# Attention scores from two float32r parts on half of the array's rows instead of three bfloat16 parts

### Which function is being tuned?

```python
def causal_attention(x):                       # 4 sequences: units 0 to 3, kind "A"
    q, k, v = heads(x @ Wq + bq), heads(x @ Wk + bk), heads(x @ Wv + bv)
    scores = einsum("bhqd,bhkd->bhqk", q, k) / 8 ** 0.5
    probs = softmax(where(causal, scores, -inf))
    return einsum("bhqk,bhkd->bhqd", probs, v) @ Wmix + bmix

def encoder_layer(x, w):                       # 4 x 2 experts: units 4 to 11, kind "B"
    x = layernorm(x + attention(x, w))         # same heads, no mask
    return layernorm(x + relu(x @ w.lin1) @ w.lin2)
```

### What does the change do?

q and k are split into two parts of type float32r: ScalarE writes the first part as float32r, one subtraction gives the second. Four pairs of parts make 32 rows; one row of ones serves the row scores, and the maximum in two parts makes rows 33 and 34 for the key scores. Groups 0 and 1 lie on partitions 0 to 63, groups 2 and 3 on 64 to 127. The row score of each slot is issued directly behind its key score. The mask product becomes two products of 64 rows each. The scratch in DRAM is float32, and the transpose of the maxima is float32.

```diff
-PARTS = 3
-KROWS = PARTS * PARTS * HD
+PARTS = 2
+HALF = 64
+PROD = PARTS * PARTS * HD
+KROWS = PROD + 1
...
-        (10, 2, "k"), (11, 2, "q2"), (12, 2, "scrq"), (12, 2, "k2"), (13, 2, "scrk"),
+        (10, 2, "k"), (12, 2, "scrq"), (13, 2, "scrk"),
-        (2, 0, "loadB"), (6, 0, "q"), (7, 0, "k"), (8, 2, "q2"), (9, 2, "k2"),
+        (2, 0, "loadB"), (6, 0, "q"), (7, 0, "k"),
...
-TENSOR_ORDER = (("T0",), ("T1", "S0", "S1", "T2", "P"), ("S2",), ("T3", "S3"))
+TENSOR_ORDER = (("T0", "S0"), ("T1", "S1", "P"), ("T2", "S2"), ("T3", "S3"))
...
-        kstk = sb("kstk", [P, NQ * NJ, S], BF16)
-        qstk = sb("qstk", [P, NQ * NJ, S], BF16)
+        kstk = sb("kstk", [P, 2 * NJ, S], F32R)
+        qstk = sb("qstk", [P, 2 * NJ, S], F32R)
...
-        q_r = sb("q_r", [P, S])
-        k_r = sb("k_r", [P, S])
-        q_parts = sb("q_parts", [P, PARTS, S], BF16)
-        k_parts = sb("k_parts", [P, PARTS, S], BF16)
+        q_hi = sb("q_hi", [P, S], F32R)
+        k_hi = sb("k_hi", [P, S], F32R)
+        q_lo = sb("q_lo", [P, S])
+        k_lo = sb("k_lo", [P, S])
-        max_r = sb("max_r", [P, 2, NJ, T])
-        max_parts = sb("max_parts", [P, 2, PARTS, NJ, T], BF16)
-        off_rows = sb("off_rows", [PARTS * NJ * T, 2, P], BF16)
+        max_parts = sb("max_parts", [P, 2, PARTS, NJ, T])
+        off_rows = sb("off_rows", [PARTS * NJ * T, 2, P])
...
         def hT_of(v):
             return h_T[:, (v if v < NA else (v - NA) // TOPK) % 2, :]
+
+        def rows_of(g, first, end):
+
+            return slice(HALF * (g // 2) + first, HALF * (g // 2) + end)
+
+        def slots_of(g):
+            return slice(NJ * (g % 2), NJ * (g % 2) + NJ)
         def tokens(a):
             return a.rearrange("(t p) d -> p t d", p=P)
...
                 if g == (2 if v == 0 else 0):
                     sp.wait_ge(scr_out, (v + 1) * LOADS["scr"] * DMA)
                 for dst, src in ((qstk, q_rows), (kstk, k_rows)):
-                    sp.dma_start(dst[0:KROWS, NJ * g:NJ * g + NJ, :], src[v % 2, g // 2, g % 2]).then_inc(stk_in[g], DMA)
+                    sp.dma_start(dst[rows_of(g, 0, PROD), slots_of(g), :].bitcast(F32), src[v % 2, g // 2, g % 2])\
+                      .then_inc(stk_in[g], DMA)
             def load_off(b, v, g):
                 evicted(sp, b.u, f"off{g}")
-                sp.dma_start(qstk[KROWS:KALL, NJ * g:NJ * g + NJ, :], off_rows[:, g % 2, :]).then_inc(off_in[g], DMA)
-
-            def store_parts(b, name, dram, parts):
+                sp.dma_start(qstk[rows_of(g, KROWS, KALL), slots_of(g), :].bitcast(F32), off_rows[:, g % 2, :])\
+                  .then_inc(off_in[g], DMA)
+
+            def store_parts(b, name, dram, hi, lo):
                 v = b.u + 2
                 for g in range(NQ):
...
         @block.gpsimd
         def _(pool):
-            chain = Chain(pool, setup_pool, 7, 0)
+            chain = Chain(pool, setup_pool, 13, 0)
             nc.gpsimd.memset(ones_row[:, :], 1.0)
             chain.link(nc.gpsimd.memset(id_f[:, :], 0.0))
             chain.link(nc.gpsimd.memset(zeros[:, :], 0.0))
             chain.link(nc.gpsimd.affine_select(out=id_f[:, :], in_=id_f[:, :], compare_op=ALU.not_equal, fill=1.0,
                                                base=0, pattern=[[-1, P]], channel_multiplier=1))
-            chain.link(nc.gpsimd.tensor_copy(id_b[:, :], id_f[:, :]))
+            for c in range(2):
+                for rows, first in ((P, HALF * c - HALF), (HALF, HALF * c)):
+                    chain.link(nc.gpsimd.affine_select(
+                        out=id_2[0:rows, c, :], in_=zeros[0:rows, :], compare_op=ALU.not_equal, fill=1.0,
+                        base=first, pattern=[[-1, P]], channel_multiplier=1))
+                    chain.link(nc.gpsimd.affine_select(
+                        out=mask_k[0:rows, c, :], in_=zeros[0:rows, :], compare_op=ALU.is_ge, fill=MASKED,
+                        base=-first, pattern=[[1, P]], channel_multiplier=-1))
...
                 q = g % 2
                 pool.wait_ge(max_done, n)
-                chain = Chain(pool, parts_chain, 3, unit * NQ + g)
-                first, rest = max_parts[:, q, 0, :, :], max_r[:, q, :, :]
-                chain.link(nc.gpsimd.tensor_copy(first, neg_max[:, q, :, :]))
-                chain.link(pool_tt(rest, neg_max[:, q, :, :], first, ALU.subtract))
-                chain.link(nc.gpsimd.tensor_copy(max_parts[:, q, 1, :, :], rest))
+                chain = Chain(pool, parts_chain, 1, unit * NQ + g)
+                first = max_parts[:, q, 0, :, :]
+                chain.link(nc.gpsimd.tensor_copy(first.bitcast(F32R), neg_max[:, q, :, :]))
                 chain.end()
-                pool_tt(max_parts[:, q, 2, :, :], rest, max_parts[:, q, 1, :, :], ALU.subtract).then_inc(parts_ready, 1)
+                pool_tt(max_parts[:, q, 1, :, :], neg_max[:, q, :, :], first, ALU.subtract).then_inc(parts_ready, 1)
             def rsqrt(i, unit):
...
                 elif name == "nm1":
                     normalise(0, u + 2, x_n, x_in)
                     if u == -2:
-                        nc.gpsimd.memset(kstk[:, :, :].bitcast(F32), TWO_ONES).then_inc(kones_made, 1)
+                        nc.gpsimd.memset(qstk[:, :, :].bitcast(F32), 0.0)
+                        nc.gpsimd.memset(kstk[:, :, :].bitcast(F32), 1.0).then_inc(kones_made, 1)
                 elif u == -2:
                     return
                 elif name in ("q", "k"):
-                    full, rest, parts = (q_f, q_r, q_parts) if name == "q" else (k_f, k_r, k_parts)
+                    whole, hi, lo = (q_f, q_hi, q_lo) if name == "q" else (k_f, k_hi, k_lo)
                     evicted(pool, u, name)
-                    pool_tt(rest[:, :], full[:, :], parts[:, 0, :], ALU.subtract).then_inc(rest_ready[name], 1)
-                elif name in ("q2", "k2"):
-                    rest, parts = (q_r, q_parts) if name == "q2" else (k_r, k_parts)
-                    wait(pool, part_ready[name[0]], u + 3)
-                    pool_tt(parts[:, 2, :], rest[:, :], parts[:, 1, :], ALU.subtract).then_inc(split[name[0]], 1)
+                    pool_tt(lo[:, :], whole[:, :], hi[:, :].bitcast(F32), ALU.subtract).then_inc(split[name], 1)
                 elif name == "preA":
                     pool.wait_ge(qa_in, u * LOADS["qa"] * DMA)
...
                     full(b, name)
                     col = 0 if name == "q" else 1
                     bias = cols_a[:, col:col + 1] if v < NA else w_in[:, v % 2, 3 * D + col:3 * D + col + 1]
-                    whole, parts = (q_f, q_parts) if name == "q" else (k_f, k_parts)
+                    whole, hi = (q_f, q_hi) if name == "q" else (k_f, k_hi)
                     nc.scalar.activation(whole[:, :], bank(b, name), ACT.Identity, bias=bias)
                     if v == 1:
                         act.wait_ge(first_out, LOADS["scr"] * DMA)
                     wait(act, scr_out, v * LOADS["scr"] * DMA)
-                    nc.scalar.activation(parts[:, 0, :], bank(b, name), ACT.Identity, bias=bias).then_inc(act_free, 1)
-                elif name in ("q2", "k2"):
-                    rest, parts = (q_r, q_parts) if name == "q2" else (k_r, k_parts)
-                    act.wait_ge(rest_ready[name[0]], u + 3)
-                    nc.scalar.activation(parts[:, 1, :], rest[:, :], ACT.Copy).then_inc(part_ready[name[0]], 1)
+                    nc.scalar.activation(hi[:, :], bank(b, name), ACT.Identity, bias=bias).then_inc(act_free, 1)
                 elif name == "v":
                     full(b, name)
                     wait(act, vpad_ready, (u + 1) * NQ)
...
                     pe.wait_ge(stk_in[g], (v + 1) * 2 * DMA)
                 wait_for_bank(("S", n))
                 dst = shared[:, use.bank(("S", n)), :]
-                h = NJ * g + c
+                h, rows = NJ * (g % 2) + c, rows_of(g, 0, KROWS)
                 keys = (t + 1) * P if knd == "A" else S
-                nc.tensor.matmul(dst[:, 0:keys], qstk[0:KROWS, h, t * P:(t + 1) * P], kstk[0:KROWS, h, 0:keys],
+                nc.tensor.matmul(dst[:, 0:keys], qstk[rows, h, t * P:(t + 1) * P], kstk[rows, h, 0:keys],
                                  start=True, stop=True).then_inc(s_full, 1)
             def key_scores(b, tick, j):
...
                     wait(pe, exp_done, b.u * NJ * TICKS + i - (RING - 1 if i else 0))
                     lo = key * P if b.steps == "A" else 0
-                    h = NJ * g + j
-                    ins = nc.tensor.matmul(st_ps[:, i % RING, lo:S], kstk[0:KALL, h, key * P:(key + 1) * P],
-                                           qstk[0:KALL, h, lo:S], start=True, stop=(b.steps == "B"))
+                    h, rows = NJ * (g % 2) + j, rows_of(g, 0, KALL)
+                    ins = nc.tensor.matmul(st_ps[:, i % RING, lo:S], kstk[rows, h, key * P:(key + 1) * P],
+                                           qstk[rows, h, lo:S], start=True, stop=(b.steps == "B"))
                     if b.steps == "A":
```

(44 more changed lines are left out.)

### What does the profiler show before the change?

The page is one execution under the profiler, slowest core; times in us unless marked ns, Lnnn a source line. Parts: engine busy times, 40 slices in busy tenths (PEclk is TensorE's granted clock), DMA queues, the critical chain, the costliest instruction groups (busy, mean ns, idle before and its releaser), DMA issues.

```text
span 763.3 us, 12847 instructions
## 1 busy us (share of the span) xinstructions
PE 687.0 (90%) x4168; PEld 288.0 (38%) x4168; DVE 516.8 (68%) x1416; ACT 471.7 (62%) x994; POOL 295.9 (39%) x663
## 2 busy tenths in 40 slices
PE   5498998899999999999999999999999999999943
PEld 2133344444454332334334334343343433433322
DVE  3465476686789988876876876786776787785111
ACT  3144564757566677776676677677668676667711
POOL 5222233616225142152443345426418225135263
PEclk9557799999999999999999999999999999999977
DMA  2761171462717316514325335224242341140100
GB/s 82 199 174 33 32 227 36 144 186 74 222 43 220 105 50 198 157 33 157 110 61 157 87 87 178 73 77 154 68 137 88 100 116 33 33 128 3 32 21 14
DMA packets 81769, 78.73 MB, mean 103 GB/s; under 512 B 6564, under 2 KB 78372, under 8 KB 81704
## 3 DMA queue, kind: packets, MB, share of 16 engines
q1 hardware_dynamic: 81704, 77.93, 35.4%
HBM read 44.81 MB, written 32.52 MB: 101 GB/s over the span
## 4 chain that ended last, share of the span: by engine, by line
PE 70%; POOL 11%; DVE 6%; ACT 6%; issue 5%; DMA 2%; SPq 1%; POOLq 0%; DVEq 0%; ACTq 0%
PE pv_ps L934 19%; PE shared L891 16%; PE st_ps L908 16%; PE shared L974 6%; PE shared L985 4%; PE shared L978 3%; POOL x_n L651 3%; ACT probs L768 2%; POOL rstd L639 2%; PE shared L962 2%; PE shared L968 2%; DVE masked L1126 1%; PE st_ps L911 1%; DVE neg_max L1129 1%; DMA k_scratch<-k_parts 1%
## 5 line engine op out<-in xcount | busy, mean ns | idle before, releaser
L768 ACT ACTIVATE probs<-st_ps 128x512 f32<-128x512 f32 (+3 forms) x768 | 373.3, 545 | 156.5 <-PE st_ps L908 100.0
L1129 DVE TENSOR_REDUCE neg_max<-shared 128x1 f32<-128x512 f32 x512 | 327.7, 682 | 82.6 <-PE shared L891 78.0
L908 PE MATMUL st_ps<-qstk,kstk 75*128 75x512 bf16 (+3 forms) x768 | 263.4, 361 | 12.0 <-ACT probs L768 10.7
L891 PE MATMUL shared<-kstk,qstk 72*128 72x512 bf16 (+3 forms) x768 | 250.6, 367 | 9.3 <-DVE neg_max L1126 3.6
L934 PE MATMUL pv_ps<-probs,vpad 128*32 128x512 f32 (+3 forms) x1536 | 189.3, 566 | 0.7 <-ACT probs L768 0.7
L1126 DVE CUSTOM_DVE_ANT_0 masked<-shared,mask_q 128x128 bf16<-128x128 f32 (+3 forms) x256 | 113.6, 486 | 61.7 <-PE shared L891 60.6
L891 PEld LDWEIGHTS shared<-kstk,qstk 72*128 72x128 bf16 x768 | 74.5, 100 | 177.5 <-DVE neg_max L1129 70.9
L908 PEld LDWEIGHTS st_ps<-qstk,kstk 75*128 75x128 bf16 x768 | 75.7, 99 | 84.6 <-ACT probs L768 34.7
L627 POOL CAST max_parts<-neg_max 128x16 bf16<-128x16 f32 x48 | 9.4, 196 | 140.8 <-DVE neg_max L1129 84.5
L911 PE MATMUL st_ps<-mask_k,id_b 128*128 128x128 bf16 x256 | 57.6, 231 | 0.0
L934 PEld LDWEIGHTS pv_ps<-probs,vpad 128*32 128x32 f32 x1536 | 30.5, 109 | 64.9 <-ACT probs L768 34.5
(11 more groups left out here) (143 smaller groups left out, 627.0 us busy)
## 6 DMA issues: line engine op xcount, KB each, us to landing
qstk<-q_scratch SPq DMA_DIRECT2D x48, 288.0 KB
kstk<-k_scratch SPq DMA_DIRECT2D x48, 288.0 KB
q_scratch<-q_parts SPq DMA_DIRECT2D x33, 384.0 KB, 3.4
k_scratch<-k_parts SPq DMA_DIRECT2D x33, 384.0 KB, 4.4
w_post<-in_w_exp SPq DMA_DIRECT2D x8, 579.5 KB, 4.8
rows_post<-in_rows_exp SPq DMA_DIRECT2D x8, 384.0 KB, 3.5
w_in<-in_w_exp SPq DMA_DIRECT2D x8, 193.0 KB, 3.7
q_scratch<-q_parts SPq DMA_DIRECT2D x6, 192.0 KB, 4.4
```

Source lines behind the costliest of these rows:

```text
L768: nc.scalar.activation(probs[:, tick % PBUF, slot, lo:S], st_ps[:, (NJ * tick + slot) % RING, lo:S], ACT.Exp, scale=SCALE).then_inc(exp_do ...
L891: nc.tensor.matmul(dst[:, 0:keys], qstk[0:KROWS, h, t * P:(t + 1) * P], kstk[0:KROWS, h, 0:keys], start=True, stop=True).then_inc(s_full, 1)
L908: ins = nc.tensor.matmul(st_ps[:, i % RING, lo:S], kstk[0:KALL, h, key * P:(key + 1) * P], qstk[0:KALL, h, lo:S], start=True, stop=(b.step ...
L1129: ins = v.tensor_reduce(found, scores, AX.X, ALU.max, negate=True)
```

### How long did it take before?

| | |
|---|---|
| median of 3 runs | 766.36 us (760.05 to 1140.51) |
| the profiled execution | 766.42 us, its span 763.3 us |
| granted TensorE clock, mean | 0.948 |
| TensorE busy | 687.0 us (90%), 4168 products |
| VectorE busy | 516.8 us (68%) |
| ScalarE busy | 471.7 us (62%) |
| GpSimd busy | 295.9 us (39%) |
| DMA | 78.73 MB, mean 103 GB/s |

### What was expected?

TensorE was taken to set the pace from 240 us on. About 65 us off eight units, 12 off four masked units and 2 before the first score gave 766 - 79 = 687 us, range 645 to 740 in 8 of 10 cases.

### Faster or slower?

The kernel now needs 10.8% more time.

The changed kernel takes 852.93 us, the median of 4 runs (840.94 to 856.19); the kernel before took 764.48 us beside it. The ratio is 1.108, with a 95% interval of 1.090 to 1.126: slower by 11%. Ratios compare fast executions alone (here 845.6 us against 763.0, their means), since some executions of a kernel run a few per cent longer at a lower clock, while the medians given here are of all. The forecast was 687 us.

A forecast was written before the change was run, and what follows sets the result against it.

The forecast's parts named there:

- TensorE sets the pace in the unmasked units: From 240 us on, TensorE is busy 58.60 of 60 us at full clock, VectorE about 45.5, ScalarE about 42.2.
- A float32r product streams at the bfloat16 pace, and the pair overlaps: Condition for key and row score of a slot on different array halves to save 0.2 us a slot.
- 0.2 us less for each of 64 slots: Eight units from 240 us on: 13 us of TensorE work each, 8 to 9 us saved, about 65 us in all.
- The longer float32r weight loads: Loads of 192 ns against 100 in bfloat16 overlap: nothing charged, but a reason for a wide upper end.
- 3 us a unit in the masked units: Four masked units, with more slack and mask products split in two beside row scores, save 12 us in all.
- 2 us less before the first score: Before the first score one split step of three is gone, saving 2 us.
- The other side: Float32r streams like float32: a slot gains 0.7 us, a unit 45, ending near 1130 us; slower by over 2%: 0.14.

### Why was the prediction wrong?

The kernel went from 764 to 853 us where 687 was forecast. The main cause is TensorE's clock: the changed score products read 33 or 35 of the array's 128 rows where the old ones read 72 or 75, and with them the granted clock fell from a mean of 0.948 to 0.815. With nothing changed but the rows read, 62 and 64 with zeros in q in the added ones, the changed kernel took 772 us at 0.915: 81 us less. With two bfloat16 parts in place of float32r the same line took the kernel from 765 us at 0.835 to 720 at 0.949.

Other runs rule out the rest as the main cause. Taking the overlap away from the changed kernel made the clock worse, 0.680 and 1124 us; float32r without overlap over 96 rows took 929 us and held full clock all through the unmasked units. The new order of issue, put into the old kernel alone, left time (760 us) and clock (0.948) as they were. Bfloat16 in place of float32r left the clock low at 33 rows (0.835 to 0.871); so the type moves the clock, but less than the rows do.

The forecast missed by 166 us. The rows account for 81 of them. The other 85 are there with 62 rows too, which took 772 us where 687 was forecast: most of the gain that was counted on did not come even where the clock was full. An estimate of their parts: 6.6 us in each of eight unmasked units (1.9 gained where 8 to 9 were forecast), 53 in all; 2 in each of four masked ones, 8 in all; and about 22 for 51 us more at half clock than before (130 against 79, at 0.43 us each, since the unmasked unit with 30 us at half clock took 13.0 longer than the one with none).

Point by point:

- TensorE sets the pace in the unmasked units, at full clock. That was right for the kernel before. The failed step is that the sum took this clock over into the changed kernel without saying so: all its durations are from a stretch at full clock. An unmasked unit of the changed kernel took 59.1 us at full clock and 72.1 us at a mean of 0.79; a masked one took 66.6 us at 0.62, where 62 rows at full clock gave 45.9.
- A float32r product streams at the bfloat16 pace, and the pair overlaps. The overlap came: the two products of a pair start together. The Trainium skill, in TensorE: Matmul & The Clock Gate, under Packing small matmuls, says that small products placed on different tiles of the array run concurrently; the trace agrees. The pace came only in part: at full clock a pair directly behind another pair starts 0.23 us after it, as single bfloat16 products did every 0.22 us, but behind a pair that follows products of another kind it is 0.33 us.
- 0.2 us less for each of 64 slots is 13 us of TensorE work in an unmasked unit, of which 8 to 9 would be had. Mis-sized: at full clock a unit gained 2 us, 61.0 to 59.1. Where the rest went can be read from one tick (four slots) of the same content in three kernels: eight score products, two float32 products over all 128 rows and eight value products, all at full clock. Below are the first instruction of each kind in turn and the first one behind the tick: the kernel before, the changed kernel, and the one with two bfloat16 parts and 62 rows. Columns are start in us, duration, engine, line and operation.

```profile
460.02 0.39 PE L891 MATMUL shared<-kstk,qstk 72*128 72x512 bf16 x1
...
460.91 1.02 PE L974 MATMUL shared<-x_T,w_post 128*128 128x512 f32 x2
461.77 0.38 PE L908 MATMUL st_ps<-qstk,kstk 75*128 75x512 bf16 x1
...
462.73 1.07 PE L934 MATMUL pv_ps<-probs,vpad 128*32 128x512 f32 x8
463.72 0.24 PE L943 MATMUL shared<-id_b,max_parts 128*48 128x128 bf16 x1
```

```profile
654.25 0.50 PE L914 MATMUL st_ps<-qstk,kstk 35*128 35x512 f32 x1
...
655.16 1.12 PE L983 MATMUL shared<-x_T,w_post 128*128 128x512 f32 x2
656.22 0.49 PE L914 MATMUL st_ps<-qstk,kstk 35*128 35x512 f32 x1
...
656.64 1.07 PE L943 MATMUL pv_ps<-probs,vpad 128*32 128x512 f32 x8
657.64 0.28 PE L952 MATMUL shared<-id_f,max_parts 128*32 128x128 f32 x1
```

```profile
370.02 0.39 PE L914 MATMUL st_ps<-qstk,kstk 64*128 64x512 bf16 x1
...
370.77 1.12 PE L983 MATMUL shared<-x_T,w_post 128*128 128x512 f32 x2
371.83 0.39 PE L914 MATMUL st_ps<-qstk,kstk 64*128 64x512 bf16 x1
...
372.15 1.06 PE L943 MATMUL pv_ps<-probs,vpad 128*32 128x512 f32 x8
373.15 0.28 PE L952 MATMUL shared<-id_f,max_parts 128*32 128x128 f32 x1
```

- From start to start the tick took 3.70, 3.39 and 3.13 us. The eight score products took 1.85 us apart, 1.33 as float32r pairs and 1.07 as bfloat16 pairs: the 0.2 us a slot is there in bfloat16, and float32r takes a third of it back. The two products over all rows, which the change does not touch, took 0.86 us before and 1.06 in both kernels with score products on half of the rows; the changed kernel without overlap shows 1.05 to 1.06 as well, so this goes with the halves and not with the overlap. So 0.31 us of the 0.8 forecast was left in the changed kernel. In ticks without such other products the fourth pair also waited some 0.2 us for ScalarE's exponentials.
- The longer float32r weight loads overlap, so nothing was charged for them. This was wrong: the type has a price at full clock too. An unmasked unit took 59.1 us in float32r and 56.4 in bfloat16 with the same rows, order and overlap, and the whole kernel 772 and 720 us, of which some is the lower clock. At full clock the load itself took 0.18 us against 0.10, and the first pair behind products of another kind took 0.50 us in place of 0.39, also where TensorE had not waited. The Trainium skill, same page, under Weight-path perf modes, says that the fast weight load needs an input type other than FP32; if float32r counts as that, the longer loads agree. The runs changed loads, bytes and product pace together, so that the loads are the whole price of the type is not shown.
- 3 us a unit in the masked units. The kernel with 62 rows took 45.9 us at full clock where the old one took 47.0 at a clock of 0.96, so at most 1; in the changed kernel the clock turned it into a loss of some 20 us in the unit shown.
- 2 us less before the first score. That came to less: the first row score started at 28.52 us in place of 29.11, the first key score at 47.20 in place of 47.28.
- The other side was seen as float32r at the pace of float32, near 1130 us. That did not happen. The 1124 us of the kernel without overlap come close to this number by chance, through the clock.

In sum, from medians: halves, overlap and two parts -46 us, float32r +52, few rows +81, together +87 of the measured 88. The split depends on the order of the steps: in bfloat16 the rows were worth 45 us and not 81.

### What carries over to other kernels?

A change that makes TensorE's products smaller in the contraction direction can lose more by the clock than it gains by packing: read the granted clock first, and look at products that the change did not touch, since their mean duration shows it at once (634 to 822 ns here). Where a product fills few of the array's rows and the clock falls, try rows of zeros: they cost nothing at full clock (59.1 us a unit with 33 rows and with 62) and here gave 81 us back. Where pairs on halves of the array take turns with products over all of its rows, price a tick as a whole: here the pairs saved 0.52 us of it and the products over all rows cost 0.20 more.

### What was not expected of the hardware?

- The clock fell most in the kernels with the highest busy share: 0.680 with TensorE busy for 96% of the span, with 33 and 35 rows in use at a time; 0.815 with pairs of them overlapped and 91% busy; 0.915 with pairs of 62 and 64 rows and 90%. Part of this is effect and not cause, as products at half clock take longer. The Trainium skill, in TensorE: Matmul & The Clock Gate, under What's actually happening, ties the gate to how busy the engine has been recently; here kernels of nearly the same busy share, 91% and 90%, were granted 0.815 and 0.915, and only the rows read differed.
- The rows that brought the clock back hold zeros in q and ones in k: they add nothing to the result and still count for the clock.
- A float32r product of 512 columns took 0.23 us from one to the next at full clock; a float32 one of the kernel before came to 1.08 us (34.7 us busy for 32 of them).
- Two products over all rows took 0.86 us behind and in front of score products from row 0 to 71 or 74, and 1.06 where the score products stand on half of the rows.
- The extra row of the changed kernel, row 32, is one in k and zero in q; it adds nothing to a row score.
